# Batch 1's recurrence moved into the first FFN, and the last two attentions' probabilities into another buffer

## The chip, the cores and the metric

One core of one Trainium2 chip runs the kernel. Its engines are TensorE (PE, matrix products and transposes), VectorE (DVE), ScalarE (ACT), GpSimd (POOL) and SyncE (SP, which starts DMAs). Each works through its own queue in order and waits at semaphores for the others. The metric is the device time of one execution in microseconds (us).

## The reference

The input is x of 4 batches x 1024 tokens x 256 channels. All of it is computed in float32, token by token or over a batch's 1024 tokens:

```python
h = x * softmax(tanh(x @ W1 + b1) @ W2 + b2)          # over one step: a weight per token
n = layernorm(h)
xn = layer_norm(n) * g1 + b1; xx = xn shifted by one token
k, v, sr = mixed(xn, xx, mix_k) @ Wk.T, mixed(.., mix_v) @ Wv.T, sigmoid(mixed(.., mix_r) @ Wr.T)
# recurrence over the 1024 tokens, channel by channel, with decay w and first u:
#   y = (e1*aa + e2*v) / (e1*bb + e2);  aa, bb decayed and v, 1 added, in a stable form
x1 = n + (sr * wkv(w, u, k, v)) @ Wo.T
xn2 = layer_norm(x1) ...; kf = relu(xk2 @ Wkf.T) ** 2      # 1024 hidden units
x2 = x1 + sigmoid(xr2 @ Wrf.T) * (kf @ Wvf.T)
h = h + x2
# attention over the 512 tokens of a batch with the highest gate = sigmoid(layernorm(h) @ Wg)
q, k, v = 16 heads of 16;  a = softmax(q k / 4)
out = h; out[kept tokens] += gate * ((a v) @ Wo)
```

## The kernel before

Four batches b = 0 to 3 run through two halves. The first half is the token pooling, the norm, the three projections, the recurrence and the FFN. The second is the attention of the kept 512 tokens. The code is written for each engine by itself: one block per engine, with the same order of named steps, and `iteration(b, a, c, n)` is one lap. LAPS gives b the recurrence and the FFN, a = b-1 the projections and scores of its attention, c = b-2 the exponentials and products of its attention, and n = b+1 the pooling, the norm and the projections. After the four laps `tail` does the attention of batch 3.

Channels are in two halves (c or d = 0, 1) of 128 partitions, tokens in two halves of 512 (q) or 8 tiles of 128. The recurrence `wkv(b, d, steps)` is DVE work on 128 x 1024 elements: a scan for the running exponent (step 0), arguments of the exponentials (1 to 5), a product (7), two scans (8, 9), numerator and denominator (10 to 15), and the product of both (16). ACT does four exponentials for each d (`wkv_exp`), and a logarithm and an exponential for the inverse (`inverse_den`), for which it loads another table. The recurrence reads k from KB, v and r from VR and works in PP, MB, EB, V2 and XN.

In the FFN, PE makes 16 hidden blocks (`hidden`, L603; 8 for each half of the tokens), which ACT reads as relu (L952) and square (L954) into HID, an alias of VR; four gate parts (`ffn_gate`, L593) and four `hidden_products` (L615), whose results kv 0 to 3 DVE consumes in `ffn(b, 0..3)`, first by L1360. After that come `router` (norm statistics), `router_scales`, `router_logits`, `gates` and `rank`: DVE compares each gate with all others tile by tile, PE sums the comparisons into PO, and from the ranks POOL scatters the kept tokens into DRAM (`scatter`, L432), from where SP loads them into SEL.

In the attention, PE transposes SEL (`kept`), makes queries and keys (`query_key`, L636), which ACT copies and DVE completes (`qk_low`, L1422), stacks them into QS and KS (`stack`), and makes 32 score blocks (`query_scores`, L671), of each of which DVE takes a maximum (L1428). The maxima go by `maxima_rows`, `max_low` and a trip through DRAM into QS. Then 16 steps of `key_scores` (L691), exponentials on ACT (L999) and `values` (L708) follow, and `sums`, `inverse_sums`, `normalise` and `head_output` (L739) finish.

PSUM results pass through two rings. PA has three banks: projections, norms, hidden blocks, gates and kv. PC has two pairs: turned x, tanh, energies, gate rows, kept, queries and keys, stacks, scores, sums, outputs. A claim waits until the step that used the slot last is done with it. So a consumer that is late holds up PE two or three claims on.

The probabilities go to four slots:

```python
SLOTS = [PR[:, 0, :, :], PR[:, 1, :, :], AT[:, :, :],
         SEL[:, :, :].rearrange("p t c -> p (t c)").rearrange("p (i n) -> p i n", n=CAP)]
```

Since two of them are AT and SEL, the loading of the next attention's tokens waits on SP for the last values (`kept`, L360).

The functions that the change touches:

## Time and profile before

| | us |
|---|---|
| median of 3 runs | 1027.21 |
| lowest, highest | 1026.74, 1028.08 |
| the profiled execution | 1026.18 |
| its span in the trace | 1024.2 |
| busy PE, DVE, ACT, POOL | 793.2, 613.2, 406.4, 108.5 |

A row of the timeline has the start and the time busy in us, the engine, the line, the operation, what is written and read, the records of that kind merged in it, and in square brackets how long the engine was idle before and which instruction released it. A product in float32 shows as two records. The granted clock of PE (PEclk) is 1.00 at 2.4 GHz and 0.50 at 1.2 GHz.

### The profile page before, as it was taken

Reading aid. Unit: us, or ns where it says so; the run is one execution under the profiler, and the core shown is the slowest. Engines: PE = TensorE matmul, PEld = TensorE weight load, DVE = VectorE, ACT = ScalarE, POOL = GpSimd, SP = SyncE. Lnnn points to the kernel's source line nnn. Section 1 sums busy time; section 2 is a strip of 40 time slices with the busy share of each in tenths; the row PEclk is TensorE's granted clock in tenths of the full one; section 3 lists DMA queues with packets and bytes.
Section 4 is the critical chain, followed back from the end, with each engine's and each line's share of the span. In section 5 each row is a group of like instructions: output and inputs, shape, how many; then the busy total and the mean of one; then the engine's idle time right before and its main releaser. Section 6 shows DMA issues by size and latency. Waiting matters only on the chain.

```text
span 1024.2 us, 9449 instructions
## 1 busy us (share of the span) xinstructions
PE 793.2 (77%) x3428; PEld 428.8 (42%) x3428; DVE 613.2 (60%) x1082; ACT 406.4 (40%) x527; POOL 108.5 (11%) x103
## 2 busy tenths in 40 slices
PE   4550899950789888868889888778889967896884
PEld 2220476620536535313546545324546452352223
DVE  1688606789745678786714778796625853108511
ACT  1142234232263222585443222684441306640381
POOL 0100001041000010400020010400020003020002
PEclk9685899985799989977999989967999987995598
DMA  8000000011000000100010000000010000010001
GB/s 293 0 0 1 0 1 21 31 44 29 1 1 1 21 4 24 55 9 0 22 21 1 24 0 24 18 4 0 21 21 1 24 23 22 21 21 3 0 4 20
DMA packets 19804, 21.23 MB, mean 21 GB/s; under 512 B 4269, under 2 KB 17319, under 8 KB 19504
## 3 DMA queue, kind: packets, MB, share of 16 engines
q1 hardware_dynamic: 15920, 16.42, 5.0%
q0 software_dynamic: 3840, 4.22, 2.4%
q8 instruction: 28, 0.46, 0.2%
q14 instruction: 16, 0.13, 0.0%
HBM read 11.96 MB, written 10.78 MB: 22 GB/s over the span
## 4 chain that ended last, share of the span: by engine, by line
PE 51%; DVE 25%; ACT 11%; issue 9%; DMA 2%; POOL 1%; SPq 0%; DVEq 0%; POOLq 0%; ACTq 0%
PE PA L615 10%; PE PA L603 8%; PE PA L569 6%; DVE NM L1428 5%; PE PO L708 4%; PE PA L580 3%; PE PA L593 3%; PE PC L671 3%; PE PC L739 2%; PE PC L636 2%; PE PC L691 2%; ACT PR L999 2%; DVE STATS L1151 2%; PE PC L519 2%; PE PA L646 1%
## 5 line engine op out<-in xcount | busy, mean ns | idle before, releaser
L1428 DVE TENSOR_REDUCE NM<-PC 128x2 f32<-128x1024 f32 x128 | 151.1, 1217 | 146.4 <-PE PC L671 146.4
L603 PE MATMUL PA<-MA,WKF 128*128 128x512 f32 x256 | 134.0, 658 | 0.6 <-DVE MA L1351 0.6
L615 PE MATMUL PA<-WVF,VR 128*128 128x256 f32 x512 | 116.0, 382 | 0.0
L615 PEld LDWEIGHTS PA<-WVF,VR 128*128 128x128 f32 x512 | 95.8, 190 | 20.1 <-issue 8.0
L580 PE MATMUL PA<-WO,KB 128*128 128x256 f32 x128 | 38.3, 467 | 76.2 <-DVE KB L1311 76.2
L691 PE MATMUL PC<-QS,KS 64*128 64x512 f32 x256 | 68.8, 570 | 34.3 <-ACT PR L999 15.1
L671 PE MATMUL PC<-KS,QS 64*128 64x512 f32 x256 | 68.7, 560 | 32.4 <-DVE NM L1428 20.2
L418 POOL TENSOR_TENSOR RS<-VE,HALF 128x4 f32<-128x4 f32 x16 | 16.3, 1020 | 572.1 <-DVE VE L1371 347.6
L952 ACT ACTIVATE V<-PA 128x512 f32<-128x512 f32 x64 | 38.2, 597 | 92.3 <-PE PA L603 92.3
L999 ACT ACTIVATE PR<-PC 128x1024 f32<-128x1024 f32 x64 | 62.3, 1028 | 28.0 <-PE PC L691 27.8
L603 PEld LDWEIGHTS PA<-MA,WKF 128*128 128x128 f32 x256 | 48.7, 205 | 56.8 <-issue 53.4
L691 PEld LDWEIGHTS PC<-QS,KS 64*128 64x128 f32 x256 | 26.6, 218 | 109.6 <-ACT PR L999 51.3
L580 PEld LDWEIGHTS PA<-WO,KB 128*128 128x128 f32 x128 | 29.9, 240 | 87.9 <-issue 48.6
L671 PEld LDWEIGHTS PC<-KS,QS 64*128 64x128 f32 x256 | 25.7, 211 | 91.8 <-DVE NM L1428 49.6
L414 POOL TENSOR_TENSOR HOLD<-HALF 128x1 f32<-128x1 f32 x25 | 17.3, 694 | 267.9 <-ACT EE L1015 193.0
L888 ACT ACTIVATE XN<-PA,VEC 128x512 f32<-128x512 f32 x32 | 23.2, 776 | 54.1 <-PE PA L502 53.9
L708 PE MATMUL PO<-PR,VV 128*32 128x512 f32 x256 | 42.8, 745 | 1.6 <-DVE RANK L1417 0.8
L432 POOL DMA_INDIRECT kept_d<-KBT,RANK x32 | 42.1, 1314 | 9.0 <-issue 9.0
L708 PE MATMUL PO<-AT,VV 128*32 128x512 f32 x128 | 40.4, 714 | 1.2 <-ACT SEL L999 1.2
L954 ACT ACTIVATE VR<-V 128x512 f32<-128x512 f32 x64 | 40.3, 630 | 2.0
L708 PE MATMUL PO<-SEL,VV 128*32 128x512 f32 x128 | 40.3, 714 | 0.0
L1440 DVE RECIPROCAL RSUM<-PC 128x32 f32<-128x32 f32 x8 | 2.6, 340 | 57.8 <-PE PC L719 57.8
(167 smaller groups left out, 1317.4 us busy)
## 6 DMA issues: line engine op xcount, KB each, us to landing
HXS<-in_x SPq DMA_DIRECT2D x4, 1024.0 KB, 5.3
out_tokens<-XA SPq DMA_DIRECT2D x8, 512.0 KB, 3.0
SEL<-kept_d SPq DMA_DIRECT2D x4, 512.0 KB, 3.6
WKF<-in_w_kf SPq DMA_DIRECT2D x1, 1024.0 KB, 7.1
WVF<-in_w_vf SPq DMA_DIRECT2D x1, 1024.0 KB, 9.3
WK<-in_w_k SPq DMA_DIRECT2D x2, 256.0 KB, 6.8
WV<-in_w_v SPq DMA_DIRECT2D x2, 256.0 KB, 7.0
WO<-in_w_o SPq DMA_DIRECT2D x1, 512.0 KB, 10.0
```

The costliest lines, as they stand in the source:

```text
L432: pool.indirect_dma_start(out=kept_d, out_offset=bass.IndirectOffsetOnAxis(ap=RANK[:, t:t + 1], axis=0), in_=KBT[:, t, :], in_offset=None, ...
L569: m = pe.matmul(dst, w[:, c, P * d:P * d + P], src[:, c, TQ * q:TQ * q + TQ], start=c == 0, stop=c == CH - 1)
L580: m = pe.matmul(dst[:, C * j:C * j + C], KB[:, d, P * t:P * t + P], WO[:, d, :], start=d == 0, stop=d == CH - 1)
L603: m = pe.matmul(dst, WKF[:, c, P * block:P * block + P], MA[:, c, TQ * q:TQ * q + TQ], start=c == 0, stop=c == CH - 1)
L615: m = pe.matmul(dst[:, C * j:C * j + C], HID[:, f, P * t:P * t + P], WVF[:, f, :], start=f == 0, stop=f == NF - 1)
L671: m = pe.matmul(dst[:, r, :], QS[64 * r:64 * r + 64, j, P * t:P * t + P], KS[64 * r:64 * r + 64, j, :], start=True, stop=True)
L691: m = pe.matmul(dst[:, i, :], KS[64 * i:64 * i + 64, j, P * t:P * t + P], QS[64 * i:64 * i + 64, j, :], start=True, stop=True)
L708: m = pe.matmul(PO[32 * i:32 * i + 32, :], VV[:, t, 4 * g + i, :], probs[:, i % 2, :], start=t == 0, stop=t == KT - 1, tile_position=(0, 3 ...
L952: act.activation(tmp, src, ACT.Relu).then_inc(s_relu[0], 1)
L954: act.activation(HID[:, f % NF, :], tmp, ACT.Square).then_inc(s_hid[0], 1)
L999: act.activation(SLOTS[(2 * step + n) % 4], src, ACT.Exp, scale=0.25).then_inc(s_p[0], 1)
L1428: dve.tensor_reduce(NM[:, t, 2 * j:2 * j + 2], src, AX.X, ALU.max, negate=True).then_inc(s_nm[0], 1)
```

## The change

Batch 1 gets buffers of its own for its head and its recurrence: the functions `tokens`, `mixing`, `decays`, `exponents`, `scratch`, `value`, `receptance`, `differences` and `normed` give for n = 1 pieces of the attention's buffers (QS and KS with what lies behind them, OT, PR, AT), which no attention uses yet, and for all others the buffers of before. Its pooling, norm and mixing are spread over batch 0's head, and its projections and recurrence over the FFN of batch 0. Laps 0 and 1 are written out as `opening(0, 1)` and `second(1, 0, 2)`, in which batch 0 is ranked behind the output projection of batch 1 instead of at the end of its own lap. What lap 1 shares with the later laps at its end is now `border`. The probabilities of attentions 2 and 3 go to LATE, four pieces of VR, so SP no longer waits before it loads the tokens of batch 3. `tail(c, a)` now does the rest of attention 2 and all of attention 3, and puts parts of both between each other. Laps 2 and 3 keep their order up to that.

Below is the core of the diff, each piece moved to the left. Left out are renamed arguments, the other seven of the nine functions and the removed text of laps 0 and 1.

```diff
+with nc.sbuf_tensor("QF", [P, 2 * CH * T], F32) as QF:
+    pass
...
+XN1 = pairs_of(KF[:, 0:CH * (T + 1)])
+PP1 = KF[:, CH * (T + 1):CH * (T + 1) + T + 1]
+MB1 = pairs_of(OT[:, :, :].rearrange("p g n -> p (g n)"))
+EB1 = pairs_of(PR[:, :, :, :].rearrange("p s i n -> p (s i n)"))
+V21 = AT[:, :, :].rearrange("p c n -> p (c n)")
+ABOVE1 = MB1.rearrange("p c t -> p (c t)").bitcast(BF16).rearrange("p (i t) -> p i t", t=T)
+EQUAL1 = V21[:, 0:NT * P // 2].bitcast(BF16).rearrange("p (i t) -> p i t", t=P)
+VAL1, REC1 = pairs_of(QF[:, 0:CH * T]), pairs_of(QF[:, CH * T:2 * CH * T])
...
+def tokens(n):
+    return XN1 if n == 1 else XN
...
+LATE = [VR[:, i // 2, i % 2, :].rearrange("p (i n) -> p i n", n=CAP) for i in range(4)]
+def slot(a, n):
+    return (LATE if a >= B - 2 else SLOTS)[n % 4]
...
-if c is not None:
+if c is not None and a < B - 1:
...
+load_x(1)
...
+def opening(b, n):
     second_norm(b, 0)
     second_norm(b, 1)
+    third_norm(b, 0)
+    third_norm(b, 1)
+    second_norm(n, 0)
+    second_norm(n, 1)
+    scatter(b, 0)
+    scatter(b, 1)
...
@@ TensorE @@
+def opening(b, n):
+    norm(b)
+    eng.wait_ge(s_w[0], ALL_LOADED)
+    project(b, "k")
+    project(b, "v")
+    project(b, "r")
+    norm(n)
+    output(b)
+    project(n, "k", range(2))
+    norm2(b, 0)
+    project(n, "k", range(2, 4))
+    norm2(b, 1)
+    hidden(b, 0)
+    hidden(b, 1)
+    project(n, "v", range(2))
+    hidden(b, 2)
+    hidden(b, 3)
+    project(n, "v", range(2, 4))
+    hidden(b, 4)
+    hidden(b, 5)
+    project(n, "r", range(2))
+    hidden(b, 6)
+    hidden(b, 7)
+    project(n, "r", range(2, 4))
+    for i in range(4):
+        ffn_gate(b, i)
+    hidden_products(b, 0, None, ())
+    hidden_products(b, 1, None, ())
+    for f in range(8, 16):
+        hidden(b, f)
+    hidden_products(b, 2, None, ())
+    hidden_products(b, 3, None, ())
+def second(b, a, n):
+    output(b, range(3))
+    gate_rows(a)
+    output(b, range(3, 4))
+    rank_clear(a)
+    norm2(b, 0)
+    rank_counts(a, 0)
+    rank_counts(a, 1)
+    norm2(b, 1)
+    for s in range(2, 5):
+        rank_counts(a, s)
+    hidden(b, 0)
+    hidden(b, 1)
+    for s in range(5, NT):
+        rank_counts(a, s)
+    for f in range(2, 8):
+        hidden(b, f)
+    for i in range(4):
+        ffn_gate(b, i)
+    kept(a)
+    own_values(a, 0)
+    own_values(a, 1)
+    hidden_products(b, 0, None, ())
+    query_key(a, 0)
+    query_key(a, 1)
+    turn_x(n)
+    eng.wait_ge(s_stk[0], 1)
+    stack(a, 0)
+    stack(a, 1)
+    hidden_products(b, 1, a, (0, 1))
+    tanh_layer(n)
+    stack(a, 2)
+    stack(a, 3)
+    some_scores(a, 2, 6)
+    energies(n)
+    for f in range(8, 16):
+        some_scores(a, 2 * f - 10, 2 * f - 8)
+        hidden(b, f)
+    maxima_rows(a, 0)
+    hidden_products(b, 2, a, (22, 23))
+    some_scores(a, 24, 27)
+    norm(n)
+    hidden_products(b, 3, a, (27, 28))
+    some_scores(a, 29, 32)
+    project(n, "k")
+    maxima_rows(a, 1)
+    border(b, a, n)
...
-def tail(a):
+def tail(c, a):
+    attend(c, range(2, 10))
     kept(a)
+    attend(c, range(10, 12))
     query_key(a, 0)
+    attend(c, range(12, 14))
     query_key(a, 1)
+    attend(c, range(14, 16))
+    values(c, NG * KT - 1)
+    stack(a, 0)
+    sums(c)
+    query_scores(a, 0)
+    query_scores(a, 1)
+    inverse_sums(c)
+    stack(a, 1)
+    for i in range(2, 7):
+        query_scores(a, i)
+    head_output(c, range(1))
+    for i in range(7, 10):
+        query_scores(a, i)
+    head_output(c, range(1, 2))
+    for i in range(10, 13):
+        query_scores(a, i)
     own_values(a, 0)
+    for i in range(13, 16):
+        query_scores(a, i)
     own_values(a, 1)
-    for i in range(4):
-        stack(a, i)
-    for i in range(16):
-        query_scores(a, i)
+    stack(a, 2)
     maxima_rows(a, 0)
+    stack(a, 3)
...
-norm(0)
-eng.wait_ge(s_w[0], ALL_LOADED)
-project(0, "k")
-project(0, "v")
-project(0, "r")
-for lap in LAPS:
+turn_x(1, range(1, 2))
+tanh_layer(1)
+energies(1)
+opening(0, 1)
+second(1, 0, 2)
+for lap in LAPS[2:]:
     iteration(*lap)
-tail(B - 1)
+tail(B - 2, B - 1)
...
@@ ScalarE @@
+def opening(b, n):
+    stacking_ready()
+    norm(b)
+    project(b, "k")
+    project(b, "v")
+    wkv_exp(b, 0, 0)
+    wkv_exp(b, 0, 1)
+    for i in range(2):
+        project(b, "r", range(i, i + 1))
+        wkv_exp(b, 0, 2 + i)
+    project(b, "r", range(2, 4))
+    norm(n)
+    act.preload_act_table_set("natural_log_exp_and_others")
+    inverse_den(b, 0)
+    for i in range(4):
+        wkv_exp(b, 1, i)
+    inverse_den(b, 1)
+    act.preload_act_table_set("exp_and_others")
+    project(n, "k", range(2))
+    norm2(b, 0)
+    project(n, "k", range(2, 4))
+    norm2(b, 1)
+    hidden(b, 0)
+    hidden(b, 1)
+    project(n, "v", range(2))
+    hidden(b, 2)
+    hidden(b, 3)
+    project(n, "v", range(2, 4))
+    hidden(b, 4)
+    hidden(b, 5)
+    wkv_exp(n, 0, 0)
+    wkv_exp(n, 0, 1)
+    for i in range(2):
+        project(n, "r", range(i, i + 1))
+        wkv_exp(n, 0, 2 + i)
+    hidden(b, 6)
+    hidden(b, 7)
+    project(n, "r", range(2, 4))
+    for i in range(4):
+        ffn_gate(b, i)
+    act.preload_act_table_set("natural_log_exp_and_others")
+    inverse_den(n, 0)
+    wkv_exp(n, 1, 0)
+    wkv_exp(n, 1, 1)
+    hidden(b, 8)
+    wkv_exp(n, 1, 2)
+    wkv_exp(n, 1, 3)
+    for f in range(9, 13):
+        hidden(b, f)
+    inverse_den(n, 1)
+    for f in range(13, 16):
+        hidden(b, f)
+    act.preload_act_table_set("exp_and_others")
+    gate_exp(b)
+def second(b, a, n):
+    gate_rows(a)
+    norm2(b, 0)
+    norm2(b, 1)
+    for f in range(8):
+        hidden(b, f)
+    for i in range(4):
+        ffn_gate(b, i)
+    kept(a)
+    own_values(a)
+    query_key(a, 0)
+    query_key(a, 1)
+    x_turned(n)
+    stack(a, 0)
+    stack(a, 1)
+    tanh_layer(n)
+    stack(a, 2)
+    stack(a, 3)
+    energies(n)
+    for f in range(8, 16):
+        hidden(b, f)
+    maxima_rows(a, 0)
+    norm(n)
+    project(n, "k")
+    maxima_rows(a, 1)
+    border(b, a, n)
...
-def tail(a):
+def tail(c, a):
+    some_exps(c, range(2, 10))
     kept(a)
+    some_exps(c, range(10, 12))
     query_key(a, 0)
+    some_exps(c, range(12, 14))
     query_key(a, 1)
+    some_exps(c, range(14, 16))
+    heads_out(c, NG - 1)
+    stack(a, 0)
+    stack(a, 1)
+    attention_out(c)
     own_values(a)
-    for i in range(4):
-        stack(a, i)
+    stack(a, 2)
     maxima_rows(a, 0)
+    stack(a, 3)
...
@@ VectorE @@
+def opening(b, n):
+    wkv(b, 0, range(4))
+    norm_scales(n)
+    norm_tokens(n)
+    wkv(b, 0, (4, 5))
+    residual(b)
+    wkv(b, 0, range(7, 16))
+    wkv(b, 1, range(4))
+    wkv(b, 0, (16,))
+    wkv(b, 1, (4, 5))
+    differ(n)
+    wkv(b, 1, range(7, 17))
+    mix_k(n)
+    norm2_add(b, 0)
+    norm2_add(b, 1)
+    norm2_stats(b, 0)
+    norm2_add(b, 2)
+    norm2_add(b, 3)
+    norm2_shift(b, 0)
+    norm2_stats(b, 1)
+    norm2_shift(b, 1)
+    mix2(b, 0)
+    mix2(b, 1)
+    mix_v(n)
+    mix_r(n)
+    mix2_r(b)
+    eng.wait_ge(s_w[0], ALL_LOADED)
+    dve.tensor_copy(KBT[:, :, C + 1:C + 2].bitcast(U32), MARK[:, 1:1 + NT].unsqueeze(2))\
+       .then_inc(s_id[0], 1)
+    wkv(n, 0, range(6))
+    wkv(n, 0, range(7, 16))
+    wkv(n, 1, range(4))
+    wkv(n, 0, (16,))
+    wkv(n, 1, (4, 5))
+    ffn(b, 0)
+    wkv(n, 1, range(7, 10))
+    ffn(b, 1)
+    wkv(n, 1, range(10, 16))
+    router(b, 0)
+    wkv(n, 1, (16,))
+    router_scales(b, 0)
+    router_logits(b, 0)
+    ffn(b, 2)
+    ffn(b, 3)
+    router(b, 1)
+    router_scales(b, 1)
+    router_logits(b, 1)
+    gates(b)
+def second(b, a, n):
+    residual(b)
+    norm2_add(b, 0)
+    norm2_add(b, 1)
+    norm2_stats(b, 0)
+    norm2_add(b, 2)
+    norm2_add(b, 3)
+    norm2_shift(b, 0)
+    norm2_stats(b, 1)
+    rank(a, range(2))
+    norm2_shift(b, 1)
+    rank(a, range(2, 5))
+    mix2(b, 0)
+    rank(a, range(5, NT))
+    rank_out(a)
+    mix2(b, 1)
+    mix2_r(b)
+    ffn(b, 0)
+    qk_low(a, 0)
+    qk_low(a, 1)
+    all_maxima(a, 0, 2)
+    ffn(b, 1)
+    all_maxima(a, 2, 6)
+    pooling(n)
+    router(b, 0)
+    all_maxima(a, 6, 8)
+    pooled(n, range(4))
+    all_maxima(a, 8, 10)
+    router_scales(b, 0)
+    all_maxima(a, 10, 12)
+    pooled(n, range(4, 8))
+    pooled_stats(n)
+    all_maxima(a, 12, 16)
+    router_logits(b, 0)
+    all_maxima(a, 16, 18)
+    norm_scales(n)
+    norm_tokens(n)
+    all_maxima(a, 18, 22)
+    max_low(a, 0)
+    all_maxima(a, 22, 24)
+    ffn(b, 2)
+    all_maxima(a, 24, 27)
+    differ(n)
+    mix_k(n)
+    all_maxima(a, 27, 29)
+    ffn(b, 3)
+    all_maxima(a, 29, 32)
+    border(b, a, n)
+def border(b, a, n):
+    router(b, 1)
+    if a is not None:
+        max_low(a, 1)
+    router_scales(b, 1)
+    if n is not None:
+        mix_v(n)
+    router_logits(b, 1)
+    if n is not None:
+        mix_r(n)
+    gates(b)
+    rank(b)
+    rank_out(b)
...
-def tail(a):
+    border(b, a, n)
+def tail(c, a):
     qk_low(a, 0)
     qk_low(a, 1)
-    all_maxima(a, 0, 16)
+    inverse_sums(c)
+    all_maxima(a, 0, 2)
+    normalise(c)
+    all_maxima(a, 2, 16)
...
+pooling(1)
 norm_scales(0)
 norm_tokens(0)
-mix(0)
+pooled(1, range(4))
+differ(0)
+mix_k(0)
 mix_v(0)
 mix_r(0)
-for lap in LAPS:
+pooled(1, range(4, 8))
+pooled_stats(1)
+opening(0, 1)
+second(1, 0, 2)
+for lap in LAPS[2:]:
     iteration(*lap)
-tail(B - 1)
+tail(B - 2, B - 1)
```

How the rows move at three places. The first is PE in the first FFN. L603 and L671 (after) are the hidden blocks, L569 and L637 the projections with their weight matrices WV and WR, PR and KF the mixed tokens of batch 1. Before:

```order
L603 MATMUL PA<-MA,WKF 128x512 x16
L593 MATMUL PA<-WRF,MB 128x256 x16
L510 MATMUL PC<-IDN,HXS 128x128 x16
L615 MATMUL PA<-WVF,VR 128x256 x16
L519 MATMUL PC<-XN,W 128x512 x4
L615 MATMUL PA<-WVF,VR 128x256 x16
L527 MATMUL PC<-W,MB 128x1 x8
```

and after:

```order
L671 MATMUL PA<-MA,WKF 128x512 x4
L637 MATMUL PA<-PR,WV 128x512 x4
L671 MATMUL PA<-MA,WKF 128x512 x4
L637 MATMUL PA<-PR,WV 128x512 x4
L671 MATMUL PA<-MA,WKF 128x512 x4
L637 MATMUL PA<-KF,WR 128x512 x4
L671 MATMUL PA<-MA,WKF 128x512 x4
L637 MATMUL PA<-KF,WR 128x512 x4
L661 MATMUL PA<-WRF,MB 128x256 x16
L683 MATMUL PA<-WVF,VR 128x256 x32
```

The value and receptance projections of batch 1 have come between the hidden blocks, and the turning, tanh and energies of batch 1 have gone to the head.

The second place is DVE in the same FFN, after: the first steps of the recurrence's second channel half (KF exponents, OT and PR arguments), then kv 0 (L1626 to L1630), product and scans (L1543 to L1552), then kv 1. Before, kv 0 and kv 1 stood there alone.

```order
L1536 SCALAR_TENSOR_TENSOR PR<-KF,DECN 128x1024
L1539 TENSOR_TENSOR PR<-KB,KF 128x1024
L1626 SCALAR_TENSOR_TENSOR EE<-EE,PA 128x512
L1628 SCALAR_TENSOR_TENSOR XA<-EE,XA 128x512
L1630 TENSOR_TENSOR XA<-HXS,XA 128x512
L1543 TENSOR_TENSOR AT<-PR,QF 128x1024
L1549 SCALAR_TENSOR_TENSOR KF<-PR 128x1024
L1552 SCALAR_TENSOR_TENSOR KF<-PR,AT 128x1024
L1626 SCALAR_TENSOR_TENSOR EE<-EE,PA 128x512
```

kv 1 has moved behind three recurrence instructions. The third is PE in the end of attention 2. Before, its last steps (L691 scores, L708 values) run through to sums, inverse and head output, and only then come the kept tokens and projections of batch 3:

```order
L691 MATMUL PC<-QS,KS 128x512 x4
L708 MATMUL PO<-PR,VV 32x512 x4
L708 MATMUL PO<-AT,VV 32x512 x2
L708 MATMUL PO<-SEL,VV 32x512 x2
L719 MATMUL PC<-IDN,OT 128x128 x16
L728 MATMUL PC<-IDN,EE 128x128 x8
L728 MATMUL PC<-IDN,PP 128x128 x8
L739 MATMUL PC<-WO,OT 128x256 x16
L627 MATMUL PC<-IDN,SEL 128x128 x8
L636 MATMUL PC<-AT,WQ 128x512 x4
L636 MATMUL PC<-AT,WK 128x512 x4
```

and after:

```order
L695 MATMUL PC<-IDN,SEL 128x128 x8
L759 MATMUL PC<-QS,KS 128x512 x4
L776 MATMUL PO<-VR,VV 32x512 x4
L759 MATMUL PC<-QS,KS 128x512 x4
L776 MATMUL PO<-VR,VV 32x512 x4
L704 MATMUL PC<-AT,WQ 128x512 x4
L759 MATMUL PC<-QS,KS 128x512 x4
L776 MATMUL PO<-VR,VV 32x512 x4
L759 MATMUL PC<-QS,KS 128x512 x4
L776 MATMUL PO<-VR,VV 32x512 x4
L704 MATMUL PC<-AT,WK 128x512 x4
```

The kept tokens (L695) and the two projections (L704) stand between the steps, in each case in the ring of PC pairs that the steps use.

## Rows read from the trace of the kernel before

**Rows 1.** The page, busy us (share of the span) and instructions of each engine.
```profile
PE 793.2 (77%) x3428; PEld 428.8 (42%) x3428; DVE 613.2 (60%) x1082; ACT 406.4 (40%) x527; POOL 108.5 (11%) x103
```

**Rows 2.** Busy time by stage: stretch, length, engines' busy us (records), PEclk, DMA.
```profile
23.20:29.80 6.60, 0.00 (x0) 0.00 (x0) 6.28 (x31) 0.00 (x0) 0.00 (x0) 0.50 0.03 10
...
118.70:204.80 86.10, 84.72 (x307) 54.80 (x308) 43.15 (x123) 32.37 (x53) 5.05 (x3) 0.98 0.05 16
204.80:262.70 57.90, 14.71 (x106) 7.52 (x104) 53.67 (x70) 19.41 (x21) 16.34 (x10) 0.67 0.10 32
262.70:286.60 23.90, 23.37 (x87) 16.66 (x88) 14.30 (x42) 6.03 (x8) 2.05 (x2) 0.87 0.00 1
286.60:400.20 113.60, 101.21 (x390) 58.27 (x389) 70.94 (x126) 37.93 (x55) 3.91 (x2) 0.95 0.02 6
857.00:887.70 30.70, 28.33 (x181) 7.81 (x177) 0.00 (x0) 27.66 (x31) 7.07 (x9) 0.96 0.05 18
...
922.50:941.70 19.20, 12.68 (x32) 4.56 (x32) 18.28 (x16) 1.11 (x1) 0.00 (x0) 0.50 0.00 0
```

**Rows 3.** Timeline of DVE in the head and batch 0's recurrence.
```profile
38.33 2.36 DVE L1225 TENSOR_TENSOR MA<-XN 128x1024 f32<-128x1024 f32 x2 [2.46 <-ACT XN L888]
...
52.30 2.29 DVE L1252 TENSOR_TENSOR_SCAN PP<-DECN,KB 128x1024 f32<-128x1024 f32 x1 [4.43 <-ACT KB L919]
...
87.19 1.23 DVE L1277 TENSOR_TENSOR V<-EB,VR 128x1024 f32<-128x1024 f32 x1 [1.19 <-ACT EB L925]
```

**Rows 4.** Timeline of PE in the first FFN.
```profile
161.81 13.98 PE L603 MATMUL PA<-MA,WKF 128*128 128x512 f32 x32
175.63 7.07 PE L615 MATMUL PA<-WVF,VR 128*128 128x256 f32 x32
...
191.69 7.03 PE L569 MATMUL PA<-MB,WK 128*128 128x512 f32 x16
```

**Rows 5.** Timeline of ACT, a hidden block's second half and two exponentials.
```profile
176.46 0.63 ACT L954 ACTIVATE VR<-V 128x512 f32<-128x512 f32 x1
...
221.89 2.00 ACT L925 ACTIVATE MB<-MB 128x1024 f32<-128x1024 f32 x2
```

**Rows 6.** Timeline of DVE, ranking batch 0 and batch 1's recurrence.
```profile
207.71 0.29 DVE L1406 TENSOR_SCALAR ABOVE<-EE,GC 128x128 bf16<-128x128 f32 x1 [2.28 <-ACT EE L962]
...
216.41 0.17 DVE L1417 CAST RANK<-PO 128x8 uint32<-128x8 f32 x1 [0.30 <-PE PO L551]
...
223.89 2.66 DVE L1159 TENSOR_SCALAR XA<-HXS,RSX,SHR 128x256 f32<-128x256 f32 x8
...
227.61 2.28 DVE L1283 TENSOR_TENSOR_SCAN XN<-EB 128x1024 f32<-128x1024 f32 x1
...
239.03 2.29 DVE L1252 TENSOR_TENSOR_SCAN PP<-DECN,KB 128x1024 f32<-128x1024 f32 x1
...
243.89 1.22 DVE L1311 TENSOR_TENSOR KB<-V,EB 128x1024 f32<-128x1024 f32 x1
```

**Rows 7.** Timeline, last product of batch 3 to its gate rows.
```profile
834.01 0.69 DVE L1360 SCALAR_TENSOR_TENSOR PP<-PP,PA 128x512 f32<-128x512 f32 x1 [2.93 <-PE PA L615]
...
843.07 1.94 PE L534 MATMUL PC<-IDN,GC 128*128 128x128 f32 x8 [8.66 <-DVE GC L1392]
```

**Rows 8.** Timeline of POOL, last scatters of batches 0 and 3.
```profile
233.16 2.01 POOL L432 DMA_INDIRECT kept_d<-KBT,RANK  x1 [0.30 <-issue]
...
865.11 0.98 POOL L432 DMA_INDIRECT kept_d<-KBT,RANK  x1 [0.31 <-issue]
```

**Rows 9.** The page, DMA issues: count, KB each, us to landing.
```profile
SEL<-kept_d SPq DMA_DIRECT2D x4, 512.0 KB, 3.6
```

**Rows 10.** Timeline of DVE, the router's scales of batch 1.
```profile
403.38 0.16 DVE L1164 SCALAR_TENSOR_TENSOR SH<-MV,RS 128x4 f32<-128x4 f32 x1 [0.53 <-POOL RS L418]
```

**Rows 11.** Timeline of DVE, low part of batch 3's queries.
```profile
908.37 1.22 DVE L1422 TENSOR_TENSOR QHL<-PC,QHL 128x1024 fp32r<-128x1024 f32 x1 [14.21 <-ACT QHL L970]
```

229 lines of the change are left out of this document (123 added, 106 removed).

## The prediction

> **What bounds the kernel now.** I read the busy shares first, then the busy time by stage, and then the timeline of single engines inside the stages, DVE first, since it is the last releaser in most waits. The reader is to see in [rows 1] that no engine fills the span: TensorE (PE) is busy 77% of it, VectorE (DVE) 60%. The stages tell them apart [rows 2]. In the first FFN (118.7 to 204.8) PE is busy 84.72 of 86.1 us and DVE 43.15. In the recurrence of the second batch (204.8 to 262.7) it is the other way round: DVE 53.67 of 57.9, PE 14.71. In 286.6 to 400.2, FFN 1 with the scores of attention 0, both are loaded, PE 101.2 and DVE 70.9 of 113.6. At the end, 857 to 887.7 is set by PE and ACT together (28.33 and 27.66 of 30.7 us for 14 steps of attention 2), and 922.5 to 941.7 by DVE (18.28 of 19.2 us for 16 maxima, 1.14 each) at a granted clock of 0.50, the lower level; between them lie its finish and the projections of attention 3.
>
> Times are of the profiled execution: span 1024.2, the run 1026.18, so 2.0 us lie around the span. The median of the runs is 1027.21, 1.0 above it.
>
> **Head.** Turning, tanh and energies of batch 1 now stand between batch 0's. PE works there while DVE pools batch 0, so only the small pooling chain of batch 1, which waits for its energies, can delay the scales of batch 0: I take 0.4 us (bounds 0 and 3). Pooling a whole batch is 6.3 us of DVE (23.2 to 29.8, the first of rows 2); it is cut in halves, and they fall into DVE's waits of 2.46 and 4.43 us [rows 3]: 0.4 us stick out. Normalising batch 1 (eight tiles, as the 2.66 us at 223.89 in rows 6) falls into the wait for the value projection and displaces about 1.3. The token differences (2.36 us) replace a wait of 1.19 us in the recurrence [rows 3]: 1.2 more. The first mixing of batch 1 lies beside the output projection, and half its key projection beside norm 2. Hidden layer 0 starts at 118.7 + 2.6 = 121.3, against 0.4 + 0.4 + 1.3 + 1.2 = 3.3 if nothing overlapped. ScalarE (ACT)'s new early wait for all weights costs nothing, since PE waits for them at the same place.
>
> **First FFN.** PE work at full clock [rows 4]: 2 x 14.0 for the hidden layer, 5 x 6.9 for gate and four products (7.07 us of 32 records, less the overlap), and now 2 x 6.9 for values and receptances of batch 1: 76 us. DVE loses some 15 us of batch 1's head and gets a recurrence of about 45, so about 73 of load: it fits, but not at every place. Two stalls follow from the order. (1) The value projection needs mixing v, which DVE reaches after both norm 2 mixings, at 128.2; PE is there at 124.8 and can start half a part early: 2.5 us. (2) DVE runs steps 0 to 5 of the recurrence from 133.5 to 141.0 (7.5 us, as 216.41 to 223.89), waits for exponentials on ACT (2.0 us for two, 0.63 for each half of a hidden block) [rows 5] till 147.7 and for the last receptance till 152.2. Then come 11.4 us from the first scan to the next half's exponent (227.61 to 239.03), 4.9 for that half's first steps (to 243.89) and 3.6 for the three behind [rows 6]: 172.1. Then it empties kv 0 (ready at 165.3) and waits again, since the last two exponentials stand in ACT's queue behind hidden block 8 (PE ends it at 173.9): step 7 at 177.4, both scans till 182.9, and only then is kv 1 emptied, at 183.6. With three PA banks, block 10 takes kv 1's bank. PE wants it at 175.6 and gets it at 183.6: 8 us. Behind that wait six blocks and two products are queued (10.3 + 13.8): PE ends at 207.8 = 121.3 + 76 + 10.5. The recurrence itself is over at 195.2 and hidden.
>
> **Ranks into FFN 1.** From the last product to the gates takes 9 us (834.0 to 843.1) [rows 7]: gates at 216.7. DVE then applies the residual (2.7), but output part 3 stands behind the gate rows on PE and needs a bank that the first addition empties (220.3). Norm 2 with its GpSimd powers, and ranking tiles 0 to 4 between (8.7 us for eight tiles, 207.71 to 216.41) [rows 6], bring the first mixing at 237. Before it was 286.6. PE is nearly idle from 213 to 237, so the start is at half clock. The same restart in 262.7 to 286.6 shows clock 0.87 [rows 2]: 6.2 us at half, a loss of 3.1; I charge 3. Ranks are out at 243.5, when PE has passed hidden block 1.
>
> **Attention 0, the new critical piece.** Ranks feed eight scatters on GpSimd (POOL). They take 18.5 us, up to the end of the issue at 233.16, under a busy DVE (that issue is 2.01 us long) and 10.9 from 855.19 with DVE idle (the last is 0.98) [rows 8]. DVE is busy for the first third: I take 14. Landing 2.3, then the load of the kept tokens 3.6 [rows 9]: 263. PE is done with the gate at 261, so 2 us stall (bounds 0 and 6.5). Of the chip: the rows have POOL's issues doubling under scans and tensor_tensor. The Trainium skill, "SBUF — State Buffer", Who interferes with whom, has descriptor generation starved by DVE's copy, cast and tensor_scalar in two-port modes, and not by tensor_tensor; by it the scatters would take 10.9 us and the stall would go, 2 us less. The trace speaks against it, so the sum stays.
>
> From 263: kept, own values and the first product till 277.8, queries and keys till 284.7, turn and stacks till about 290, second product 298, tanh and stacks 306. Before, 18 of the 32 maxima were done here; now two. From 306 PE and DVE are tied by two PC pairs. DVE has 30 maxima (34), pooling, router and norm of batch 2 (16), FFN and mixing work (12): it ends the last maximum at 375.5. The first key projection has to wait for score 31 (373) and ends at 380.5, and maxima_rows 1 stands behind it on PE and ACT, so that max_low, ahead of the router's scales on DVE, ends at 382.6. Before, these scales began at 403.4 [rows 10]. From there on the queues are the same. **Gain up to lap 2: 403.4 - 382.6 = 20.8 us.** Of 50 us won at the first mixing, 29 are given back, since attention 0 starts 20 us after the FFN that is to hide it. Laps 2 and 3 cost what they cost (nothing in them moves but names).
>
> **Tail.** Kept, query and key of attention 3 move between steps of attention 2. PE is full there (28.3 of 30.7), so they don't vanish: kept costs 1.5, each projection 3.5 on PE, 1.0 on ACT, and 0.6 to 1 because the next score waits for the pair that qk_low empties (1.22 on DVE) [rows 11]: 12.5 in all, so steps end at 900.2. Then PE has stack, sums, scores 0 to 15, head output 7.1 and own values 3.5 (32 and 16 records of the size of a product, rows 4) and stack 2, and DVE 2.4 + 2 beside 18.3 of maxima; a head output in one of two pairs leaves DVE with nothing for about 2.5 us each time. I get the first maxima rows at 936.2 against 941.7. **Gain 5.5 us** (0 to 16: nothing hidden, and the 19.2 us of maxima hidden but for 3). Loading kept tokens early is free; the gates' load still waits for the additions of attention 2, at about 933, before the 938 at which the queue needs to be free.
>
> **Sum.** 1026.2 - 20.8 - 5.5 = 999.9; on the scale of the median 1001.
>
> **Rivals.**
> *The stalls don't come.* If DVE and ACT run ahead by 3 us each time, the 8 and 2.5 go, and the tail gains 3 more: 987. For it: I charged each handover in full, and the upper clock behind 922.5, where a score takes 12.68/16 = 0.79 us of PE at the lower, would return some of the tail's time. Against: ACT's order is fixed, exponentials behind block 8.
> *Half clock in the mixed stretch.* From 311 to 346 PE has a hidden block (1.7) and two scores (0.8) in each 4.4 us, 57%. In 922.5 to 941.7 the clock stayed at half with 12.7 of 19.2 us at half, 33% in full-clock terms. At half a pair needs 5.0 instead of 4.4: 8 x 0.7, and some 5 in the products behind: 1012. Against: before, 286.6 to 400.2 kept 0.95. The Trainium skill, "TensorE: Matmul & The Clock Gate", Part 1, has the gate follow how busy the array has been; by that rule the same two stretches bracket this one.
> *The last attention's insertions break the pipeline (slower).* Place: attention 2's steps with projections between. If the waits there bring the clock to half, a step takes 2 x 28.33/14 = 4.0 us instead of 2.2 and the 8 us put in between take 16: 14 x 1.8 + 8 = 33 more, 1034. It decides from about 80% of that stretch at the lower clock. For it: the round trip over ACT and DVE behind each projection, 3 us in which PE has one score. Against: 0.96 there now, and what is put in is dense.
> *The recurrence isn't hidden*: FFN 0 would wait for all of it. DVE's 73 us of load in 86 speak against; it would be 1024.
>
> **Chances.** Forecast (992 to 1008) 0.52; fewer stalls 0.20; half clock or a slower lap 1 (1009 to 1024) 0.21; not hidden 0.02; slower 0.05. The range of 983 to 1017 leaves out the end of the gains, the top of the third case and the last two. A measurement can tell 0.2% from no change: faster 0.94, same 0.02, slower 0.04.
>
> **What would show it.** PE: hidden 0 at 121 to 122; a hole before block 10 of FFN 0 of about 8 us, ended by DVE's EE/EB chain; FFN 1's first block at 237; attention 0's kept transposes at 263, released by the load; the last score of attention 0 near 373; the start of lap 2's recurrence at about 402 instead of 422.8; first maxima rows of attention 3 some 5 us earlier relative to attention 2's first step. Wrong it is if DVE's maxima end well before 370, the granted clock in 305 to 350 is under 0.8, or attention 0's kept tokens come well before or after 263.

## The result, and the profile after

The changed kernel takes 1016.35 us in the median of 12 runs (1009.73 to 1020.87) against 1026.64 for the kernel before (12 runs): ratio 0.9892, 95% interval 0.9874 to 0.9911. That is 10.3 us won, where 26 were forecast. The time lies in the range of 983 to 1017, but near its upper end, and 15 us off the forecast of 1001.

The median falls into the forecast's third case (1009 to 1024, chance 0.21), not into that of the forecast itself (992 to 1008, 0.52).

Two things make up the 15. The execution that was traced is the shortest of the twelve, 1009.73 us with a span of 1007.7: it wins 16.5 us against the 1026.18 of the one traced before, where 26.3 were summed up. Of these 9.8 us, 3.0 are missing at the scales in front of lap 2, 1.3 between these and the ranks of batch 1, and 6.0 in the tail; 0.5 came in between. Another 6.6 us lie between this execution and the median. (Together that is 1.0 more than 15, since the forecast had put its sum 1.0 higher for the median.) The head of the page of after:

```profile
span 1007.7 us, 9450 instructions
PE 802.6 (80%) x3428; PEld 436.0 (43%) x3428; DVE 612.6 (61%) x1082; ACT 405.3 (40%) x527; POOL 101.6 (10%) x105
L671 PE MATMUL PA<-MA,WKF 128*128 128x512 f32 x256 | 133.7, 658 | 9.6 <-DVE EE L1626 7.8
```

PE's share rises from 77% [rows 1] to 80%. The last line is the FFN's hidden layer: of its 9.6 us of waiting, 7.8 are one hole, released by VectorE's emptying of a product (L1626). The stages of the first half, by windows (columns as in [rows 2]):

```profile
118.70:209.20 90.50, 81.79 (x271) 50.90 (x270) 66.86 (x87) 43.02 (x63) 1.04 (x2) 0.96 0.02 6
209.20:238.60 29.40, 17.57 (x104) 13.51 (x102) 26.45 (x90) 4.35 (x6) 3.02 (x3) 0.64 0.17 54
238.60:263.80 25.20, 24.01 (x99) 14.15 (x100) 8.90 (x19) 13.23 (x21) 9.53 (x10) 0.94 0.14 42
305.00:350.00 45.00, 35.62 (x98) 15.10 (x95) 37.60 (x90) 11.46 (x19) 3.94 (x2) 0.78 0.00 1
311.00:350.00 39.00, 31.29 (x82) 13.59 (x83) 34.00 (x87) 8.93 (x16) 3.94 (x2) 0.81 0.00 1
350.00:386.00 36.00, 28.74 (x124) 18.80 (x121) 23.78 (x34) 7.23 (x12) 1.01 (x1) 0.99 0.09 31
```

VectorE now has 66.86 us in FFN 0, where it had 43.15 [rows 2]: the recurrence is hidden there. The stretch between the FFNs is 29.4 us instead of 57.9 + 23.9. But 311 to 350, with the eight hidden blocks beside 16 maxima, has VectorE busy 34 of 39 us and TensorE at a granted clock of 0.81. In 305 to 350 it is 0.78, and under 0.8 there was one of the forecast's own signs of being wrong.

How the steps of the forecast came out in this trace:

| step | forecast | after |
|---|---|---|
| hidden block 0 of FFN 0 | 121.3 | 122.4 |
| wait of the value projection for its mixing | 2.5 us | 0.7 us |
| block 10, and the wait ahead of it | 183.6, 8 us | 183.3, 7.8 us |
| end of the last product | 207.8 | 209.2 |
| gate rows of batch 0 | 216.7 | 218.5 |
| first hidden block of FFN 1 | 237 | 238.6 |
| ranks of batch 0 | 243.5 | 244.4 |
| kept tokens of attention 0 | 263 | 261.5 |
| tanh and stacks done | 306 | 306.5 |
| granted clock in 305 to 350 | not under 0.8 | 0.78 |
| last maximum of attention 0 ends | 375.5 | 378.3 |
| scales of the router in front of lap 2 | 382.6 (gain 20.8) | 385.6 (gain 17.8) |
| steps of attention 2 longer by | 12.5 | 14.4 |
| from their end to the first maxima rows | 36.0 | 39.4 |
| first maxima rows, counted from the ranks of batch 3 | 5.5 earlier | 0.3 earlier |

### The profile page after: what moved, and what is told of

Same layout as the page of the kernel before. It is cut to its first block, busy times and chain, and to the rows that moved or that the text cites. A ratio compares the mean times of both kernels' runs of the same rounds, so it can differ in the third digit from the quotient of the medians.

```text
span 1007.7 us, 9450 instructions
## 1 busy us (share of the span) xinstructions
PE 802.6 (80%) x3428; PEld 436.0 (43%) x3428; DVE 612.6 (61%) x1082; ACT 405.3 (40%) x527; POOL 101.6 (10%) x105
## 4 chain that ended last, share of the span: by engine, by line
PE 52%; DVE 25%; ACT 11%; issue 8%; DMA 2%; POOL 1%; SPq 0%; DVEq 0%; POOLq 0%; ACTq 0%
PE PA L683 9%; PE PA L671 8%; PE PA L637 7%; DVE NM L1696 5%; PE PO L776 4%; PE PA L661 3%; PE PA L648 3%; PE PC L704 3%; PE PC L807 3%; PE PC L739 3%; PE PC L759 2%; PE PC L586 2%; ACT VR L1179 2%; DVE STATS L1414 2%; PE PA L714 1%
## 5 line engine op out<-in xcount | busy, mean ns | idle before, releaser
L671 PE MATMUL PA<-MA,WKF 128*128 128x512 f32 x256 | 133.7, 658 | 9.6 <-DVE EE L1626 7.8
L739 PE MATMUL PC<-KS,QS 64*128 64x512 f32 x256 | 66.6, 545 | 38.2 <-DVE NM L1696 26.1
L671 PEld LDWEIGHTS PA<-MA,WKF 128*128 128x128 f32 x256 | 49.0, 205 | 66.5 <-issue 54.9
L759 PEld LDWEIGHTS PC<-QS,KS 64*128 64x128 f32 x256 | 26.3, 216 | 113.7 <-ACT PR L1179 36.6
L1179 ACT ACTIVATE VR<-PC 128x1024 f32<-128x1024 f32 x64 | 61.8, 1029 | 31.6 <-PE PC L759 31.2
L469 POOL TENSOR_TENSOR RS<-VE,HALF 128x4 f32<-128x4 f32 x16 | 16.3, 1017 | 546.0 <-DVE VE L1637 370.7
L648 PE MATMUL PA<-WO,KB 128*128 128x256 f32 x128 | 35.2, 438 | 35.2 <-DVE KB L1577 33.7
L776 PE MATMUL PO<-VR,VV 128*32 128x512 f32 x256 | 40.0, 700 | 1.5 <-ACT VR L1179 0.9
L483 POOL DMA_INDIRECT kept_d<-KBT,RANK x32 | 36.8, 1149 | 9.1 <-issue 9.1
L807 PE MATMUL PC<-WO,OT 128*128 128x256 f32 x128 | 31.2, 404 | 4.9 <-ACT QS L1162 2.3
L1058 ACT ACTIVATE XN<-PA,VEC 128x512 f32<-128x512 f32 x28 | 20.6, 778 | 34.9 <-PE PA L568 34.5
L1179 ACT ACTIVATE PR<-PC 128x1024 f32<-128x1024 f32 x32 | 31.0, 1022 | 4.5 <-PE PC L759 4.5
L661 PE MATMUL PA<-WRF,MB 128*128 128x256 f32 x128 | 30.1, 385 | 0.0
```

Of the source, the lines that this page charges most:

```text
L648: m = pe.matmul(dst[:, C * j:C * j + C], KB[:, d, P * t:P * t + P], WO[:, d, :], start=d == 0, stop=d == CH - 1)
L661: m = pe.matmul(dst[:, C * j:C * j + C], MB[:, c, P * t:P * t + P], WRF[:, c, :], start=c == 0, stop=c == CH - 1)
L671: m = pe.matmul(dst, WKF[:, c, P * block:P * block + P], MA[:, c, TQ * q:TQ * q + TQ], start=c == 0, stop=c == CH - 1)
L739: m = pe.matmul(dst[:, r, :], QS[64 * r:64 * r + 64, j, P * t:P * t + P], KS[64 * r:64 * r + 64, j, :], start=True, stop=True)
L759: m = pe.matmul(dst[:, i, :], KS[64 * i:64 * i + 64, j, P * t:P * t + P], QS[64 * i:64 * i + 64, j, :], start=True, stop=True)
L776: m = pe.matmul(PO[32 * i:32 * i + 32, :], VV[:, t, 4 * g + i, :], probs[:, i % 2, :], start=t == 0, stop=t == KT - 1, tile_position=(0, 3 ...
```

## Experiments

Each kernel was timed against the kernel before. Besides the medians, the traces are compared by stretches between two marks. The stretch from the ranks of batch 1 to those of batch 3, some 430 us, is the same code in all kernels and shows how much a trace differs from another without any edit. Code cuts are shortened.

**The change again.** No edit.

> The changed kernel, unchanged. Its twelve runs so far lie between 1009.7 and 1020.9 us, in two groups, and the time goes with the granted clock (0.876 for the shortest, 0.862 for the longest); the one execution that was traced is the shortest. Theory A: one or two stretches of the kernel fall to the lower clock in some executions and not in others; then a second trace that is longer than 1007.7 us shows every stage alike but for these, by some 5 to 10 us in all. Theory B: the clock is a little lower everywhere; then every PE-bound stage is longer by the same share, about 1%. If the trace is again a short one (under 1011 us) it tells nothing of this. Median of the runs: 1014 to 1017, ratio 0.988 to 0.991.

Measured: 1014.51 us (1007.64 to 1016.15), ratio 0.987 (0.9845 to 0.9895); its trace is one of the longer ones, span 1014.1. Kept tokens of attention 0 are transposed at 260.95 (261.54 in the first trace), the ranks of batch 1 come at 409.61 (406.22), those of batch 3 at 843.08 (837.92). So 4.0 of the 6.4 us lie between kept tokens and ranks of lap 1, 1.8 in laps 2 and 3, 1.2 behind; 0.6 were won ahead of it. The granted clock in 305 to 350 is 0.74 here:

```profile
305.00:350.00 45.00, 35.31 (x91) 15.11 (x92) 37.67 (x90) 10.85 (x18) 3.95 (x2) 0.74 0.00 1
```

Two hidden blocks of that stretch in the first trace of the change, PE's timeline:

```profile
320.73 1.98 PE L671 MATMUL PA<-MA,WKF 128*128 128x512 f32 x4
335.46 1.98 PE L671 MATMUL PA<-MA,WKF 128*128 128x512 f32 x4
```

and in the second:

```profile
320.19 1.98 PE L671 MATMUL PA<-MA,WKF 128*128 128x512 f32 x4
335.20 3.78 PE L671 MATMUL PA<-MA,WKF 128*128 128x512 f32 x4
```

The second row of each is the same block. It takes 1.98 us at the upper level of the clock (2.4 GHz) and 3.78 at the lower (1.2 GHz). The same program gets the lower one at different blocks; in 350 to 384 the granted clock is 0.99 in the one and 0.89 in the other. Theory A stands, though not for one stretch: it is spread over those in which TensorE works and waits by turns.

**Head alone.** Before's tail, slots and load wait in the changed kernel:

```diff
-            tail(B - 2, B - 1)     # kept, query, key of 3 between the steps of 2; finish of 2 among scores of 3
+            attend(c, range(2, 16)); finish(c)
+            kept(a); query_key(a, 0); query_key(a, 1); own_values; stacks; scores ...
```

> The change without its tail: head, first FFN, second lap as in the changed kernel, but attention 2 and attention 3 one behind the other, with the probability slots and the load wait of the kernel before. Theory A (from the trace of after: 17.0 us are won when attention 2 begins and 16.5 at the end, so the tail gives nothing): 1010 to 1011 in a run at the clock of the traced one, as the changed kernel itself, ratio 0.984 to 0.990. Theory B (the forecast's own 5.5 us of the tail are there and were lost by chance in the traced run): 1015 or more, 5 us longer than the changed kernel. Theory C: the spread of 11 us from run to run sits in the tail; then these runs agree within 3 us, about 1009 to 1012, and this kernel's median is 4 to 6 us below the changed kernel's.

Measured: 1012.12 us (1007.73 to 1016.91), ratio 0.9864 (0.9839 to 0.9889). All of the gain is there without the tail, and so is the spread: theories B and C fall. Its trace has the ranks of batch 1 at 412.15, later still than the repeat, with three blocks of lap 1 at 3.78 us.

**Tail alone.** The kernel before with only the new tail:

> The kernel before with only the new tail: projections of attention 3 between the steps of attention 2, its first scores beside the finish of attention 2, four probability slots in the FFN's inner layer, no wait ahead of the load of its kept tokens. Head, FFN 0 and lap 1 as before. Theory A (the tail gives nothing): 1024 to 1028, ratio 0.998 to 1.002. Theory B (5.5 us as forecast): 1020 to 1022, ratio 0.9945. Theory C (the tail brings the spread, and costs in most runs): runs between 1026 and 1037, ratio 1.003 to 1.006.

Measured: 1024.88 us (12 runs), ratio 0.9989 (0.9977 to 1.0001). The tail is worth 0 to 2 us, not 5.5. Its trace has the steps and insertions of attention 2 as in after: 48.9 us from the ranks of batch 3 to the sums, 32.7 before. Of these 1.8 are the first stack, which now stands ahead of the sums, so the steps end 47.0 us behind the ranks. The projection of the queries looks like this:

```profile
879.40 3.70 PE L642 MATMUL PC<-AT,WQ 128*128 128x512 f32 x8
883.03 0.51 PE L697 MATMUL PC<-QS,KS 64*128 64x512 f32 x2
885.55 0.50 PE L697 MATMUL PC<-QS,KS 64*128 64x512 f32 x2 [2.01 <-DVE QHL L1448]
```

One score fits into the free pair; the second waits 2.01 us until ScalarE and VectorE have emptied the projection's pair, high part first, then low part. The forecast had charged 1.0 for ScalarE and 0.6 to 1 for the pair, and its sum of 12.5 holds both in full, so this round trip is what it had. Behind the keys stands the same wait, 2.01.

**Product 1 first.** In FFN 0 on VectorE:

```diff
                 ffn(b, 0)
-                wkv(n, 1, range(7, 10))
                 ffn(b, 1)
-                wkv(n, 1, range(10, 16))
+                wkv(n, 1, range(7, 16))
```

> The changed kernel with one move on VectorE in the first FFN: product 1 (ffn part 1) is emptied directly behind part 0, ahead of steps 7 to 9 of the second half of batch 1's recurrence. In the trace of after TensorE waits 7.8 us for this bank ahead of hidden block 10 (till 183.3), and product 1 was ready at 171.7. Theory A (the hole is a matter of order alone): the bank comes at about 174.7, the hole goes, hidden block 10 starts at 175.5, PE ends the FFN 7 to 8 us earlier (202 instead of 209.2), and the time falls by 7 to 8 us. Theory B (VectorE is the bound behind it: recurrence, router and gates of batch 0 all stand on it): the hole goes but the gates come at most 3 us earlier, since VectorE's recurrence ends at 197 instead of 195. Rival C: the won time is given back at attention 0, which waits for its scatters, then 3 to 5 us of it reach the end.

Measured: 1005.65 us (1002.92 to 1009.59), ratio 0.9806 (0.9785 to 0.9828): 9 to 11 us below the change, and theory A. VectorE in the trace of after, then PE:

```profile
173.28 0.69 DVE L1630 TENSOR_TENSOR XA<-HXS,XA 128x512 f32<-128x512 f32 x1
177.02 1.23 DVE L1543 TENSOR_TENSOR AT<-PR,QF 128x1024 f32<-128x1024 f32 x1 [3.05 <-ACT PR L1104]
178.17 2.28 DVE L1549 TENSOR_TENSOR_SCAN KF<-PR 128x1024 f32<-128x1024 f32 x1
180.37 2.27 DVE L1552 TENSOR_TENSOR_SCAN KF<-PR,AT 128x1024 f32<-128x1024 f32 x1
182.55 0.66 DVE L1626 SCALAR_TENSOR_TENSOR EE<-EE,PA 128x512 f32<-128x512 f32 x1
183.27 12.30 PE L671 MATMUL PA<-MA,WKF 128*128 128x512 f32 x24 [7.82 <-DVE EE L1626]
```

and in this kernel:

```profile
173.74 0.68 DVE L1626 SCALAR_TENSOR_TENSOR EE<-EE,PA 128x512 f32<-128x512 f32 x1
176.88 1.23 DVE L1543 TENSOR_TENSOR AT<-PR,QF 128x1024 f32<-128x1024 f32 x1 [1.01 <-ACT PR L1104]
171.71 13.90 PE L671 MATMUL PA<-MA,WKF 128*128 128x512 f32 x32
188.58 14.08 PE L683 MATMUL PA<-WVF,VR 128*128 128x256 f32 x64 [2.98 <-ACT V L1132]
```

VectorE empties product 1 in the time in which it waited 3.05 us for the exponentials anyway, and the recurrence loses nothing (step 7 at 176.88 instead of 177.02). All eight blocks run without a gap. ScalarE then makes the next wait, 2.98. The ranks of batch 0 come at 239.2 instead of 244.4 and the kept tokens at 256.4 instead of 261.5: nothing is given back at attention 0. These 5.1 us are what the traces show at the edit's own place; the medians are 9 to 11 us apart, and where the rest comes from isn't shown.

**Rows early.** With the edit before, in lap 1 on PE and ScalarE:

```diff
-                project(n, "k")
-                maxima_rows(a, 1)
+                project(n, "k", range(1))
+                maxima_rows(a, 1)
+                project(n, "k", range(1, 4))
```

> The kernel with product 1 emptied first (1005.65 us), and in lap 1 the second half of the maxima's rows is turned behind the first of the four parts of batch 2's key projection instead of behind all four, on TensorE and on ScalarE. In the trace of that kernel VectorE waits 6.23 us for these rows (till 381.4), and TensorE 4.34 us for the mixing behind them (till 385.0); the last maximum ends at 373.2. Theory A (the wait is a matter of order): the rows are turned at about 374, the router's scales of batch 1 start at 375.7 instead of 382.2, TensorE's wait goes, and the ranks of batch 1 come 4.3 us earlier: 1001 to 1002, ratio 0.9765. Theory B (the first key projection is needed at once behind the ranks and the time comes back in the border): under 1.5 us.

Measured: 997.48 us (996.63 to 997.78), ratio 0.9722 (0.9705 to 0.9739). 8.2 us instead of 4.3 in the medians, 6.3 in the spans of the two traces (1001.9 and 995.6). In after VectorE, then PE:

```profile
384.96 0.68 DVE L1701 TENSOR_TENSOR OT<-PA,OT 8x512 fp32r<-8x512 f32 x1 [4.63 <-ACT OT L1171]
388.53 6.91 PE L637 MATMUL PA<-EB,WV 128*128 128x512 f32 x12 [4.34 <-DVE EB L1431]
```

and with the edit:

```profile
376.86 0.68 DVE L1703 TENSOR_TENSOR OT<-PA,OT 8x512 fp32r<-8x512 f32 x1 [1.06 <-ACT OT L1172]
375.93 5.32 PE L637 MATMUL PA<-MB,WK 128*128 128x512 f32 x12
381.08 4.46 PE L637 MATMUL PA<-EB,WV 128*128 128x512 f32 x10
```

The wait of VectorE falls to 1.06 us and PE's 4.34 is gone. From the ranks of batch 0 to those of batch 1 it is 157.2 us instead of the 163.4 with product 1 first, and from these to the first scan of lap 2 13.8 instead of 16.6; 1.8 us of it come back in lap 3. So the forecast had seen this queue ("maxima_rows 1 stands behind it on PE and ACT") and its end, 382.6, but had not asked what leaving it is worth. The five runs agree within 1.2 us.

**Projections side by side.** On the kernel with product 1 first:

```diff
-                attend(c, range(10, 12)); query_key(a, 0)
-                attend(c, range(12, 14)); query_key(a, 1)
-                attend(c, range(14, 16))
+                attend(c, range(10, 13)); query_key(a, 0); query_key(a, 1)
+                own_values(a, 0); own_values(a, 1)      # from among the scores
+                attend(c, range(13, 16))
```

> The kernel with product 1 emptied first (1005.65 us), and in the tail query and key projection of attention 3 stand directly behind one another between steps 12 and 13 of attention 2, with both parts of its own values behind them, instead of two steps apart and the values among the scores. In the trace TensorE waits 2.02 and 2.01 us behind the two projections, for VectorE's low parts, in all 16.3 us for three insertions against 12.5 forecast. Theory A (the price of an insertion is the round trip that stands bare behind it): both waits go, the 4.0 us of own values fill them, and the head outputs and scores, with less TensorE work between them, end 2 to 4 us earlier; time from the ranks of batch 3 to the first rows of attention 3 84 us instead of 86.5; 1002 to 1004. Theory B (ScalarE is the bound there, with 33.5 us busy of 49, and the waits only move): under 1 us.

Measured: 1002.3 us (1001.51 to 1005.42), ratio 0.9778 (0.9758 to 0.9798), 3.35 us below its base. PE's timeline of the kernel that has this edit and the one before together (below):

```profile
853.42 3.70 PE L704 MATMUL PC<-AT,WQ 128*128 128x512 f32 x8
856.96 3.60 PE L704 MATMUL PC<-AT,WK 128*128 128x512 f32 x8
860.39 3.62 PE L714 MATMUL PA<-WV,AT 128*128 128x256 f32 x16
863.94 0.73 PE L759 MATMUL PC<-QS,KS 64*128 64x512 f32 x4
```

The keys' projection covers the round trip of the queries, the own values that of the keys; both waits of 2.0 are gone. That shows the price of an insertion: its own time plus a bare round trip.

**Scores among the steps.** As that, but the projections two steps earlier, and two stacks and seven scores of attention 3 between steps 11 to 15 of attention 2.

> As the run with the projections side by side, but one step earlier, and stacks 0 and 1 and seven scores of attention 3 stand between steps 11 to 15 of attention 2, so that VectorE, idle in 45 of these 49 us, does seven of the 16 maxima there. In the trace of after VectorE's maxima between the end of the steps (886) and the rows (924.4) took 18.3 us of the 38, and TensorE 31 us. Theory A (VectorE's idle time under the steps is free): each score costs TensorE 0.75 us in the steps and takes its 1.14 us and its handover from the stretch behind: first rows 5 to 8 us earlier than in the run with the projections side by side, 996 to 999. Theory B (that stretch is bound by TensorE as much as the steps are, so that a score costs the same at either place): within 1.5 us of that run.

Measured: 1006.43 us (1005.18 to 1006.82), ratio 0.9806 (0.9788 to 0.9823), 4 us slower than side by side. Theory A falls, and B was too kind. In the steps:

```profile
883.92 0.50 PE L759 MATMUL PC<-QS,KS 64*128 64x512 f32 x2 [0.90 <-DVE NM L1702]
...
888.30 0.50 PE L759 MATMUL PC<-QS,KS 64*128 64x512 f32 x2 [1.10 <-DVE NM L1702]
```

VectorE's time was free, but the two pairs weren't: a step's own scores now wait behind the maxima. The sums come at 893.9 instead of 879.6, the first rows at 919.3 instead of 916.2.

**Idle matmuls in lap 1.** 24 of 128x512 on the kernel with product 1 first:

> The kernel with product 1 emptied first (1005.65 us), with idle matmuls of 128x512 on a free bank, three between the two scores of each of the eight blocks of the second half of FFN 1 (24 in all, 0.22 us each at the upper clock; nothing reads them). Two traces of the same changed kernel differ by 4.0 us between the kept tokens of attention 0 (261.5 and 261.0) and the ranks of batch 1 (406.2 and 409.6), the longer one with more of that stretch at the lower clock. Theory A (the time there hangs on the granted clock, and the clock on how much TensorE does): the clock of 305 to 345 rises from 0.8 to over 0.95, the spread of the runs falls below 3 us, and the time by 1 to 4 us in spite of 5 us more work, which lies in waits for VectorE. Theory B (the stretch is bound by VectorE's maxima and the clock follows from that): no gain, or up to 5 us longer.

Measured: 1020.35 us (1018.43 to 1023.15), ratio 0.995 (0.9931 to 0.9968), 15 slower. They cost more than I had said, since each is two records of fp32:

```profile
314.88 2.84 PE L864 MATMUL PO<-WKF 128*128 128x512 f32 x6
```

2.84 us a block, 0.95 each and not 0.22. The clock of 305 to 345 did rise, from 0.73 to 0.91, but TensorE became full (40.0 us of 40). This run measures the load, not the clock.

**The three edits together.**

> The three edits that gained, in one kernel: product 1 emptied ahead of the recurrence in FFN 0, the second maxima's rows behind one part of the key projection in lap 1, and in the tail the two projections of attention 3 side by side with its own values behind them. The first two measured 997.5 us together, the third 3.35 us by itself (1005.65 to 1002.3). Theory A (they act at different places and add): 994 to 995, ratio 0.969. Theory B (one of them rests on the slack that another takes): 996 or more.

Measured: 995.47 us (993.86 to 997.61), ratio 0.9708 (0.9691 to 0.9724). 2.0 below the kernel with two edits, where 3.35 were hoped for: the sums of attention 2 come 2.6 us earlier after the ranks of batch 3, the first rows 3.1, but the stretch from first to second rows takes 35.0 us at a granted clock of 0.60 instead of 33.1 at 0.71.

**Two moves more.** On that kernel:

```diff
-                all_maxima(a, 22, 24); ffn(b, 2); all_maxima(a, 24, 27)       # VectorE, lap 1
+                all_maxima(a, 22, 26); ffn(b, 2); all_maxima(a, 26, 27)
-                all_maxima(a, 27, 29); ffn(b, 3); all_maxima(a, 29, 32)
+                all_maxima(a, 27, 31); ffn(b, 3); all_maxima(a, 31, 32)
-                hidden 9 to 12, inverse_den(n, 1), hidden 13 to 15            # ScalarE, FFN 0
+                hidden 9 to 15, inverse_den(n, 1)
```

> As the kernel with the three edits, with two moves more. In lap 1 VectorE takes maxima 24 and 25 ahead of emptying product 2, and 29 and 30 ahead of product 3: in the traces TensorE waits 2.7 us at each of these places for a pair that VectorE empties only behind the product. In FFN 0 ScalarE takes the last two steps of batch 1's recurrence (the logarithm and its exponential) behind hidden block 15 instead of behind block 12, where TensorE waits 2.99 us ahead of product 2. Theory A (both are waits of order): 2.1 us at each place in lap 1 and 3.0 in FFN 0, of which the gates of batch 0 show all: 987 to 989. Theory B (in lap 1 the banks take the pairs' place: the transposes behind need the bank of product 2): 3 us in all, 991 to 992.

Measured: 989.39 us (988.27 to 990.52), ratio 0.9642 (0.9629 to 0.9655), the fastest of all: 36 us below the kernel before and 27 below the change. PE in FFN 0 and in lap 1:

```profile
185.59 13.98 PE L683 MATMUL PA<-WVF,VR 128*128 128x256 f32 x64
352.48 0.50 PE L739 MATMUL PC<-KS,QS 64*128 64x512 f32 x2 [1.08 <-DVE NM L1694]
363.84 0.50 PE L739 MATMUL PC<-KS,QS 64*128 64x512 f32 x2 [0.27 <-DVE NM L1694]
369.38 0.60 PE L747 MATMUL PA<-IDN,NM 128*8 128x128 f32 x4 [1.99 <-DVE NM L1694]
```

The wait ahead of product 2 (2.98) is gone, those of 2.7 are 1.08 and 0.27, and 1.99 of them stand again ahead of the rows. Theory A.

**A little idling filled.** On the kernel with three edits, one idle matmul of 128x256 in each block:

> As the kernel with the three edits, with one idle matmul of 128x256 between the two scores of each of the eight blocks of the second half of FFN 1 in lap 1 (0.47 us each at the upper clock, 3.8 in all, where 24 of 128x512 took 2.84 us a block and cost the earlier kernel 15 us). TensorE waits 1.5 to 1.9 us there in most blocks for VectorE. Theory A (the lower clock in this stretch costs time and a little work keeps it up): granted clock of 305 to 345 from 0.73 to over 0.9, ranks of batch 1 1 to 3 us earlier relative to its first product. Theory B (VectorE sets the pace, and the clock only stretches TensorE's waits away): the same time within 1 us, whatever the clock. Theory C (the matmul delays the score behind it, and the score VectorE): 2 to 4 us longer.

Measured: 998.0 us (993.8 to 1003.36), ratio 0.9726 (0.9701 to 0.9751): 2.5 slower, with a spread of 10. In place it does what theory A says: from the kept tokens to the first rows 85.2 us instead of 87.7, granted clock 0.90 instead of 0.84. 1.2 of it are lost up to the ranks. Then the 430 us that are the same code in both kernels (first this one, then that with three edits):

```profile
394.00:831.70 437.70, 369.65 (x1618) 198.46 (x1618) 287.07 (x486) 189.84 (x245) 50.26 (x45) 0.89 0.06 13
```

```profile
396.00:827.00 431.00, 364.86 (x1619) 195.60 (x1618) 286.92 (x486) 189.97 (x245) 50.26 (x45) 0.89 0.06 13
```

The same instructions take 437.7 and 431.0 us. VectorE's and ScalarE's busy times agree within 0.2, PE's differs by 4.8. The mean granted clock is the same to two digits, but single stretches differ: the same hidden block stands in both traces (first this kernel, then that with three edits) as

```profile
508.58 2.55 PE L671 MATMUL PA<-MA,WKF 128*128 128x512 f32 x4
```

```profile
507.86 1.98 PE L671 MATMUL PA<-MA,WKF 128*128 128x512 f32 x4
```

and the granted clock of this piece of code, 43 us long, is 0.92 and 0.96. So I put the 4.8 us down to the clock.

**Idle matmuls in the tail.** Twelve of 128x256 behind scores 10 to 21, on the fastest kernel:

> As the fastest kernel so far (989.39 us), with an idle matmul of 128x256 behind each of scores 10 to 21 of attention 3 in the tail (12 in all, 0.47 us each at the upper clock). In its trace the lower clock is granted in 884.9 to 898.6, 912.2 to 936.1 and 942.9 to 953.2, and TensorE waits 0.34 to 0.63 us for VectorE at each of these scores. Theory A (the lower clock follows from TensorE's idling there, and costs time only behind it, where key scores and values are bound by TensorE and ScalarE): the maxima keep their pace, the clock of 902 to 922 goes from 0.5 to over 0.8, and the stretch from the first to the second rows, now 35.0 us, shrinks by 2 to 4 us: 986 to 987. Theory B (the idle matmuls only delay scores, and the clock falls where it fell): 989 to 993. As the small filling in lap 1 did, it may win at its place and lose again later; the two rows of the maxima tell the one from the other.

Measured: 991.57 us (990.64 to 992.81), ratio 0.9676 (0.966 to 0.9693), 2.2 slower. The filling got through at first (first rows 82.4 us after the ranks of batch 3 instead of 82.9), then the clock fell all the same, and with it the filling itself cost more than VectorE's pace of 1.13:

```profile
905.18 0.70 PE L862 MATMUL PO<-WKF 128*128 128x256 f32 x2
908.29 1.22 PE L862 MATMUL PO<-WKF 128*128 128x256 f32 x2
```

A score of 0.79 and a filling of 1.22, which overlap a little, make 1.9 us from score to score. From first to second rows it took 38.8 us instead of 35.0. Theory B.

## Why the prediction was wrong

Right, within 2 us, were the head, FFN 0 with the hole ahead of block 10 and its cause, the restart of FFN 1, the ranks, and attention 0 at 306. Several of these held by errors that cancel, which is luck. In FFN 0 the value projection waited 0.71 us for its mixing, not 2.5, but the six blocks behind the hole took 12.1 us (183.27 to 195.41, granted clock 0.85), not 10.3:

```profile
126.75 3.95 PE L637 MATMUL PA<-PR,WV 128*128 128x512 f32 x8 [0.71 <-DVE PR L1431]
```

The stall of 2 us for the kept tokens isn't there: PE goes from the gate into the transposes at 261.54 without a gap, since the gate ended 0.5 us later than forecast and the scatters took less than the 14 us that I had put between both ends. Four of their eight issues in after, on GpSimd:

```profile
245.43 1.34 POOL L483 DMA_INDIRECT kept_d<-KBT,RANK  x1 [0.27 <-issue]
247.08 1.48 POOL L483 DMA_INDIRECT kept_d<-KBT,RANK  x1 [0.30 <-issue]
...
250.18 0.98 POOL L483 DMA_INDIRECT kept_d<-KBT,RANK  x1 [0.30 <-issue]
...
255.40 0.97 POOL L483 DMA_INDIRECT kept_d<-KBT,RANK  x1 [0.30 <-issue]
```

From 244.6 to 256.4 they are 11.8 us, and only the two issues beside VectorE's mixing are longer, by 0.4 and 0.5, not doubled as in [rows 8]. The Trainium skill, "SBUF — State Buffer", Who interferes with whom, has descriptor generation slowed by copy, cast and tensor_scalar and not by tensor_tensor; beside the tensor_tensor and scalar_tensor_tensor here little is lost, so for this stretch the rule was nearer than my sum. It does not hold for the kernel before, where the issue of 2.01 us at 233.16 stands beside this row, and there the measurement decides:

```profile
233.11 1.21 DVE L1295 TENSOR_TENSOR V<-MB,XN 128x1024 f32<-128x1024 f32 x1
```

And the first product and the projections of attention 0 ended 3.4 us ahead of the forecast (281.3 instead of 284.7), which the turns and stacks gave back, with waits of 1.57 and 0.45 us and stacks of 1.22 instead of 0.73 us.

Three steps failed.

*"From 306 ... it ends the last maximum at 375.5 ... From there on the queues are the same. Gain up to lap 2: 20.8 us."* Mis-sized: 378.3 and 17.8 in the shortest execution. What I had as the rival of half clock in the mixed stretch came in part. The granted clock in 311 to 350 is 0.81, and rows of it are at the lower level: the energies 3.58 us, blocks of 3.78, 2.84 and 3.22 instead of 1.98, some 4 us over the upper level in the blocks alone, of which waits for VectorE hid a part. The small filling, which raised the clock there, won 2.5 us at that place.

The queues behind the scales are the same, but not their time. The value projection of batch 2 is PE's first work behind a wait of 4.34 us (its row stands above, at 388.53) and takes 6.91 us. Before, no such wait stood there, and the same twelve records took

```profile
406.44 5.59 PE L569 MATMUL PA<-EB,WV 128*128 128x512 f32 x12
```

These 1.3 us are the difference between 17.8 and the 16.5 won at the ranks of batch 1. In the repeat, another block and the products behind are at the lower level, and the gain at these ranks falls from 16.5 to 13.1 (422.70 - 406.22 and 422.70 - 409.61), in the trace of the head alone to 10.6. The repeat's traced run is a median one (1016.15), so this is the larger part of the 6.6 us between the first traced execution and the median, as far as these traces can say.

*"Gain 5.5 us"* of the tail. Nothing of it came: 0.5 lost in the traced execution (17.0 us ahead at the ranks of batch 3, 16.5 at the end), 1.7 won between the same marks in the trace of the tail alone, ratio 0.9989. Two terms were too small. "12.5 in all" measured 14.4 (the sums begin at 886.86, but the steps end at 885.01, where the first stack begins). Of the 1.9 us more, 0.2 are the kept tokens and 0.3 the two projections with their waits; behind the projections stand rows at the lower clock (the values of one step 1.93 us at 871.05 instead of 1.06), which I take for the rest. And from the end of the steps to the first rows I had 36.0 us, and it took 39.4, in the tail alone 39.1. There the step was that a head output "leaves DVE with nothing for about 2.5 us each time":

```profile
908.87 3.49 DVE L1696 TENSOR_REDUCE NM<-PC 128x2 f32<-128x1024 f32 x3 [5.36 <-PE PC L739]
915.48 3.49 DVE L1696 TENSOR_REDUCE NM<-PC 128x2 f32<-128x1024 f32 x3 [3.12 <-PE PC L739]
```

5.36 and 3.12 us are 3.5 more than twice 2.5. The first of the two head outputs took 5.96 us on PE (at 902.44), the second 3.72, so part of it is at the lower clock again.

*"on the scale of the median 1001"*. I took the one traced execution's place in the runs of before for that of the changed kernel. The runs of before lie within 5 us, those of the change within 11. I take it that the change has put more of the kernel into stretches in which TensorE works and waits by turns, and that the clock there differs from execution to execution; that this makes the spread was not shown. The stated range held the median only because it took in most of the half-clock case.

The rival that the stalls don't come was out: the 8 us came as 7.8. But the hole was a matter of the order, and moving one line took it away.

What stays open: which of the stretches makes which of the two groups of runs, since of the runs without a trace only the mean clock is known (0.876 to 0.862); and why the spread is 1.2 us in the kernel with rows early and 11 in the change. That idle matmuls don't pay is shown only for these three fillings.

## What to carry to other kernels

Where a forecast finds an 8 us hole that comes from the order of one queue, that is an edit and not a cost: here two such moves (a product emptied ahead of three steps that wait anyway, rows turned behind one part of a projection instead of four) took the median from 1016.4 us (1014.5 in the repeat) down to 997.5, which is more than the 10.3 us of the change itself. What is put between steps that share two buffers costs its own time plus the bare round trip of its buffer; put two of them side by side, or something that needs no such buffer behind them. And an idle engine isn't free room while the buffers in front of it are the ones that a full engine waits for.

## What the runs showed of the hardware

The same 430 us of code took between 430.5 and 433.5 us in twelve of the fourteen traces, 434.6 and 437.7 in the two others, with the same instructions. In 311 to 350 of the change TensorE is busy 31.3 of 39 us and waits 1.92 us at most, and still the granted clock goes to its lower level and back there, and at other instructions in the repeat. The Trainium skill, "TensorE: Matmul & The Clock Gate", Part 1, says that the gate does not start anew with the kernel, so that the point of a change depends on where the work falls; that block 335.2 is at the lower level in one execution and at the upper in the other agrees. A wait can cost more than its own length: behind 4.34 us of it the same twelve records took 6.91 us instead of 5.59. For a change worth under 5 us, one trace against one trace says little; the stretch that holds the edit has to be compared by itself.
